# Two attention layers with experts: layer 0's attention front in another order, relative-position products of two lines, V's bias added later

### Which function is being tuned?

```python
def get_rel_pos(q_size, k_size, rel_pos):
    idx = jnp.arange(q_size)[:, None] - jnp.arange(k_size)[None, :] + (k_size - 1)
    return rel_pos[idx]
...
Rh = get_rel_pos(H, H, rel_pos_h)
Rw = get_rel_pos(W, W, rel_pos_w)
qr = q.reshape(B * NH, H, W, HD)
rel_h = jnp.einsum('bhwc,hkc->bhwk', qr, Rh)
rel_w = jnp.einsum('bhwc,wkc->bhwk', qr, Rw)
attn = jnp.einsum('bmd,bnd->bmn', q, k) * scale
attn = attn.reshape(B * NH, H, W, H, W)
attn = attn + rel_h[:, :, :, :, None] + rel_w[:, :, :, None, :]
...
p = jax.nn.softmax(attn, axis=-1)
o = jnp.einsum('bmn,bnd->bmd', p, v)
...
x = x + conv0(ln(x));  t = t + experts0(ln(t));  x = x + conv1(ln(x));  t = t + experts1(ln(t))
```

### What was edited?

In layer 0 PE now projects Q first, then K; the relative-position products follow at once, each over the moving columns of its own line and the next one (96 in place of 48; the second line's result is written over by the next product, and the last line of an axis stays at 48); then V, after `rest_landed` and after ACT has read banks 5 and 6 (`rel_half` 2); then 2 filler matmuls in place of 10, and the scores. `rel_psum` counts every 8 lines, so that ACT and DVE can start with each bank. In both layers V goes to bank 6 in place of bank 4, its bias is added by DVE after the maximum of head 2, the first `weigh` waits for it, and 4 filler matmuls (`KEEP_FIRST`, bank 5) stand between the scores of pair 1 and the first turn. SP issues Q's weights ahead of K's, and `rel_t` ahead of V's.

```diff
--- before.py
+++ after.py
@@ -61,7 +61,7 @@
 CONST_W = C_QK + 2 * 2 * HG
 SCRATCH = HG * TOK * 3 + (HB + TRING - 3) * TT * TOK
 
-KEEP_START, KEEP_SCORES, KEEP_ROUTE, KEEP_PLACE, KEEP_NORM = 12, (10, 7), 15, 3, 16
+KEEP_START, KEEP_SCORES, KEEP_FIRST, KEEP_ROUTE, KEEP_PLACE, KEEP_NORM = 12, (2, 7), 4, 15, 3, 16
 LN_EPS = [1e-6, 1e-5, 1e-6, 1e-5]
 
 
@@ -353,11 +353,11 @@
         def _(sp):
             sp.dma_start(x[:], x_in.rearrange("(t p) c -> p t c", p=P)).then_inc(x_landed, 16)
             sp.dma_start(const[:], const_in[:, 0:CONST_W]).then_inc(const_landed, 16)
+            sp.dma_start(att[0:CH, :, W_Q:W_K], weights[0][:, :, W_Q:W_K]).then_inc(q_landed, 16)
             sp.dma_start(att[0:CH, :, W_K:W_V], weights[0][:, :, W_K:W_V]).then_inc(k_landed, 16)
-            sp.dma_start(att[0:CH, :, W_Q:W_K], weights[0][:, :, W_Q:W_K]).then_inc(q_landed, 16)
+            sp.dma_start(rel_t[:], rel_in).then_inc(rel_landed, 16)
             sp.dma_start(att[0:CH, :, W_V:W_END], weights[0][:, :, W_V:W_END]).then_inc(rest_landed, 16)
             sp.dma_start(par[:], params).then_inc(par_landed, 16)
-            sp.dma_start(rel_t[:], rel_in).then_inc(rel_landed, 16)
             sp.dma_start(onehot[:], const_in[:, CONST_W:CONST_W + TOK]).then_inc(rel_landed, 16)
             sp.dma_start(bias1[:], bias1_in).then_inc(bias_landed, 16)
             sp.dma_start(bias2[0:E, :], bias2_in).then_inc(bias_landed, 16)
@@ -417,7 +417,7 @@
                         nc.gpsimd.tensor_tensor(k_lo[:, g], kT[:, g], k_hi[:, g].bitcast(F32), ALU.subtract).then_inc(k_split, 1)
                     if layer == 0:
                         for g in range(HG):
-                            pool.wait_ge(rel_ready, 2 * (g + 1))
+                            pool.wait_ge(rel_ready, HG + g + 1)
                             pool.wait_ge(rel_rounded, g + 1)
                             nc.gpsimd.tensor_tensor(rel_lo[:, g], relT[:, g], rel_hi[:, g].bitcast(F32), ALU.subtract).then_inc(rel_split, 1)
                 else:
@@ -500,8 +500,8 @@
                                          bias=bias_qk[:, layer, g:g + 1]).then_inc(done, 1)
                 if layer == 0:
 
-                    act.wait_ge(rel_psum, 1)
                     for half in range(2):
+                        act.wait_ge(rel_psum, half + 1)
                         rows = relT[:].rearrange("p g (r c) -> p r g c", c=GRID)[:, 8 * half:8 * half + 8]
                         nc.scalar.activation(rows, bank[5 + half][:, 0:HG * P].rearrange("p (r g c) -> p r g c", r=8, g=HG),
                                              ACT.Copy, scale=small[:, 1:2]).then_inc(rel_half, 1)
@@ -630,34 +630,38 @@
                         nc.vector.tensor_scalar(part[:, g, :], bank[g // 2][:, (g % 2) * TOK:(g % 2 + 1) * TOK],
                                                 bias_qk[:, layer, HG + g:HG + g + 1], SCALE,
                                                 ALU.add, ALU.mult).then_inc(done, 1)
+                def add_v():
+                    dve.wait_ge(v_psum, layer + 1)
+                    dve.wait_ge(par_landed, 16)
+                    for t in range(TT):
+                        nc.vector.tensor_tensor(v1[:, t, :, 0:HD], bank[6][:, t * C:(t + 1) * C].rearrange("p (h d) -> p h d", d=HD),
+                                                par[:, layer, B_V:B_V + C].rearrange("p (h d) -> p h d", d=HD), ALU.add).then_inc(v_ready, 1)
+
                 for g in range(HG):
 
                     dve.wait_ge(q_ready, HG * layer + g + 1)
                     dve.wait_ge(q_rounded, HG * layer + g + 1)
                     nc.vector.scalar_tensor_tensor(q_parts[:, g], q_round[:, g].bitcast(F32), small[:, 3:4], qT[:, g],
                                                    ALU.mult, ALU.add).then_inc(q_split, 1)
-                    if g == 0:
-                        dve.wait_ge(v_psum, layer + 1)
-                        dve.wait_ge(par_landed, 16)
-                        for t in range(TT):
-                            nc.vector.tensor_tensor(v1[:, t, :, 0:HD], bank[4][:, t * C:(t + 1) * C].rearrange("p (h d) -> p h d", d=HD),
-                                                    par[:, layer, B_V:B_V + C].rearrange("p (h d) -> p h d", d=HD), ALU.add).then_inc(v_ready, 1)
                 if layer == 0:
 
-                    dve.wait_ge(rel_psum, 2)
                     dve.wait_ge(rel_half, 2)
-                    for g in range(HG):
-                        for half, b in enumerate((7, 3)):
+                    for half, b in enumerate((7, 3)):
+                        dve.wait_ge(rel_psum, 3 + half)
+                        for g in range(HG):
                             cols = relT[:, g, :].rearrange("p (r c) -> p c r", c=GRID)[:, 8 * half:8 * half + 8]
                             new = bank[b][:, 0:HG * P].rearrange("p (c g r) -> p c g r", c=8, g=HG)[:, :, g]
                             nc.vector.scalar_tensor_tensor(cols, new, small[:, 2:3], cols, ALU.mult, ALU.add).then_inc(rel_ready, 1)
-                        dve.wait_ge(rel_ready, 2 * (g + 1))
-                        nc.vector.tensor_copy(rel_hi[:, g], relT[:, g]).then_inc(rel_rounded, 1)
+                            if half == 1:
+                                dve.wait_ge(rel_ready, HG + g + 1)
+                                nc.vector.tensor_copy(rel_hi[:, g], relT[:, g]).then_inc(rel_rounded, 1)
                 for h in range(HEADS + 2):
                     if h < HEADS:
                         dve.wait_ge(scores_psum, layer * HEADS + h + 1)
                         nc.vector.tensor_reduce(neg_max[:, h, :], bank[h % HB][:].rearrange("p (t k) -> p t k", t=TT),
                                                 AX_X, ALU.max, negate=True).then_inc(max_ready, 1)
+                    if h == 2:
+                        add_v()
                     if h >= 2 and not turned_by_act(layer * HEADS + h - 2):
                         head = layer * HEADS + h - 2
                         dve.wait_ge(probsT_psum, head + 1)
@@ -1006,6 +1010,8 @@
                 heads = range(layer * HEADS + g * HB, layer * HEADS + (g + 1) * HB)
                 for head in heads[-3:]:
                     wait_probsT(pe, head)
+                if g == 0:
+                    pe.wait_ge(v_ready, TT * (layer + 1))
                 if g >= 2:
                     pe.wait_ge(o_copied, HG * layer + g - 1)
                 for k in range(TT):
@@ -1017,25 +1023,23 @@
                             ins.then_inc(o_psum, 1)
 
             def attend(layer):
-                if layer == 0:
-                    pe.wait_ge(k_landed, 16)
-                else:
+                if layer == 1:
                     pe.wait_ge(att_landed, 16)
-                for g in range(HG):
-                    last = project(bank[g // 2][:, (g % 2) * TOK:(g % 2 + 1) * TOK],
-                                   W_K + g * P)
-                last.then_inc(k_psum, 1)
+                def project_k():
+                    for g in range(HG):
+                        last = project(bank[g // 2][:, (g % 2) * TOK:(g % 2 + 1) * TOK], W_K + g * P)
+                    last.then_inc(k_psum, 1)
+
+                def project_q():
+                    for g in range(HG):
+                        last = project(bank[2 + g // 2][:, (g % 2) * TOK:(g % 2 + 1) * TOK], W_Q + g * P)
+                    last.then_inc(q_psum, 1)
+
                 if layer == 0:
                     pe.wait_ge(q_landed, 16)
-                for g in range(HG):
-                    last = project(bank[2 + g // 2][:, (g % 2) * TOK:(g % 2 + 1) * TOK], W_Q + g * P)
-                last.then_inc(q_psum, 1)
-                if layer == 0:
-                    pe.wait_ge(rest_landed, 16)
-                for t in range(TT):
-                    last = project_tokens(bank[4][:, t * C:(t + 1) * C], t, slice(W_V, W_V + C))
-                last.then_inc(v_psum, 1)
-                if layer == 0:
+                    project_q()
+                    pe.wait_ge(k_landed, 16)
+                    project_k()
 
 
 
@@ -1049,9 +1053,19 @@
                                 pe.wait_ge(q_rounded, HG)
                             window = rel_t[:, axis, GRID - 1 - i:GRID - 1 - i + P]
                             at = (i % 8) * HG * GRID
-                            last = nc.tensor.matmul(bank[banks[i // 8]][:, at:at + HG * GRID], window, lines[:, i],
+                            wide = 1 if i + 1 == GRID else 2
+                            last = nc.tensor.matmul(bank[banks[i // 8]][:, at:at + wide * HG * GRID], window, lines[:, i:i + wide],
                                                     start=True, stop=True)
-                        last.then_inc(rel_psum, 1)
+                            if i % 8 == 7:
+                                last.then_inc(rel_psum, 1)
+                    pe.wait_ge(rest_landed, 16)
+                    pe.wait_ge(rel_half, 2)
+                else:
+                    project_k()
+                    project_q()
```

(5 more changed lines are left out.)

### What did one profiled run look like?

One profiled execution on the slowest core, in us unless ns is written; L12 is line 12 of the kernel. 1 busy time (PEld: TensorE's weight loads), 2 busy tenths in 40 slices (PEclk: granted clock), 3 DMA queues, 4 the chain that ended last, 5 costly groups with the idle time before them and its releaser, 6 DMA issues.

```text
span 242.5 us, 4306 instructions
## 1 busy us (share of the span) xinstructions
PE 222.1 (92%) x1608; PEld 200.1 (83%) x1608; DVE 110.5 (46%) x368; ACT 66.7 (27%) x193; POOL 41.0 (17%) x62
## 2 busy tenths in 40 slices
PE   7999899868999999999999989798785999999993
PEld 7799777557888999999999779566474999999992
DVE  2341687468722222222222326848488637433321
ACT  2031277413222222221212213566210022110110
POOL 4220300014970000000000023000034950000000
PEclk9996899997999999999999999859998899999999
DMA  6999999914000000000000002999400000500001
GB/s 167 378 433 426 433 446 438 412 29 127 0 3 0 0 3 1 3 0 0 3 0 0 7 3 78 433 418 428 206 0 1 1 3 0 195 3 0 0 3 39
DMA packets 4491, 31.04 MB, mean 128 GB/s; under 512 B 584, under 2 KB 2064, under 8 KB 2192
## 3 DMA queue, kind: packets, MB, share of 16 engines
q1 hardware_dynamic: 4464, 30.69, 32.0%
HBM read 30.50 MB, written 0.20 MB: 127 GB/s over the span
## 4 chain that ended last, share of the span: by engine, by line
PE 81%; DVE 8%; ACT 4%; POOL 4%; issue 3%; DVEq 0%; ACTq 0%; POOLq 0%
PE bank L1163 16%; PE bank L1150 12%; PE bank L1148 7%; PE bank L1152 7%; PE bank L932 6%; PE bank L1001 6%; PE bank L1171 5%; PE bank L956 4%; PE bank L1052 4%; PE bank L986 4%; PE bank L1013 3%; POOL scratch L443 3%; PE bank L1135 2%; PE bank L1180 1%; ACT scratch L520 1%
## 5 line engine op out<-in xcount | busy, mean ns | idle before, releaser
L1163 PE MATMUL bank<-w,scratch 128*96 128x192 f32 (+2 forms) x228 | 52.0, 330 | 0.0
L1150 PE MATMUL bank<-xe_lo,w 128*128 128x192 f32 (+3 forms) x168 | 43.3, 339 | 0.0
L766 DVE TENSOR_TENSOR scratch<-scratch,bank 128x96 f32<-128x96 f32 (+5 forms) x60 | 15.2, 253 | 53.4 <-ACT scratch L478 52.5
L1163 PEld LDWEIGHTS bank<-w,scratch 128*96 128x96 f32 (+2 forms) x228 | 30.7, 164 | 1.5 <-issue 0.3
L1148 PE MATMUL bank<-scratch,w 128*128 128x96 f32 (+3 forms) x168 | 30.7, 264 | 0.0
L478 ACT ACTIVATE scratch<-bank 128x96 f32<-128x96 f32 (+5 forms) x60 | 15.0, 250 | 55.5 <-PE bank L1152 55.5
L1148 PEld LDWEIGHTS bank<-scratch,w 128*128 128x128 f32 (+3 forms) x168 | 27.8, 185 | 2.7 <-issue 2.7
L1152 PE MATMUL bank<-scratch,w 128*128 128x96 f32 (+3 forms) x168 | 29.9, 259 | 0.0
L1152 PEld LDWEIGHTS bank<-scratch,w 128*128 128x128 f32 (+3 forms) x168 | 29.0, 185 | 0.4
L932 PE MATMUL bank<-ones 128*128 128x128 f32 x162 | 25.1, 323 | 1.4 <-POOL ones L391 1.4
L932 PEld LDWEIGHTS bank<-ones 128*128 128x128 f32 x162 | 24.1, 236 | 1.4 <-POOL ones L391 1.4
(11 more groups left out here) (163 smaller groups left out, 265.7 us busy)
## 6 DMA issues: line engine op xcount, KB each, us to landing
w<-experts_dram SPq DMA_DIRECT2D x9, 1152.0 KB, 12.2
w<-experts_dram SPq DMA_DIRECT2D x1, 3624.0 KB, 40.7
w<-experts_dram SPq DMA_DIRECT2D x1, 3024.0 KB, 32.8
w<-experts_dram SPq DMA_DIRECT2D x1, 2496.0 KB, 26.2
w<-experts_dram SPq DMA_DIRECT2D x1, 2016.0 KB, 20.7
w<-experts_dram SPq DMA_DIRECT2D x1, 1704.0 KB, 16.6
w<-experts_dram SPq DMA_DIRECT2D x1, 1416.0 KB, 12.0
w<-experts_dram SPq DMA_DIRECT2D x1, 1272.0 KB, 9.0
```

The lines of the kernel that those rows point to most:

```text
L766: nc.vector.tensor_tensor(hidden[0:m, n % RING, 0], silu_g[0:m, n % 2, :], up_bank(n)[0:m, 1], ALU.mult).then_inc(sems["hidden_vec"], 1)
L1150: nc.tensor.matmul(tile.rearrange("p u s -> p (u s)"), w0[:, begin + short:begin + short + m], lo.rearrange("p u s -> p (u s)"), start=Fal ...
L1163: ins = nc.tensor.matmul(y_bank(e)[0:SLOTS, 0:C], hidden[0:m, n % RING, u], w0[0:m, begin + at:begin + at + C], start=t == 0 and u == 0, s ...
```

### What were the times without the change?

| | us |
|---|---|
| runs of the kernel before | 250.05, 244.79, 244.36; median 244.79 |
| the profiled execution's own time | 244.58 |
| its span, first to last instruction | 242.5 |
| around the span | 2.1 |
| mean granted clock | 0.955 |

### What happened to the run time?

The edit saved 2.7% of the run time.

The changed kernel takes 238.21 us (median of 6 runs, 237.59 to 239.30); the ratio to the kernel before is 0.973, interval 0.9696 to 0.9764, against a forecast of 237.7 us in 235.0 to 241.8. The profiled execution takes 238.23 us, span 236.1, mean granted clock 0.972 in place of 0.955.

A forecast was written before the change was run, and what follows sets the result against it. PE was taken to bound the kernel, partly at half clock. From the profiled 244.6 us, minus 5.4 ahead of layer 0's scores, plus 0.3 for V's bias, minus 1.8 in layer 1's loop: 237.7 us, range 235.0 to 241.8 us.

The forecast's parts named there:

- Bound and order: Ahead of layer 0's scores: PE sets the time, products start at 12.68 us, filler and low parts end together; 5.4 us gained.
- The clock in the products: Layer 0's relative-position products: 96-column passes keep full clock, the main assumption; 2.1 us gained from the clock.
- Two lines a product: Layer 0's products: 64 passes of 96 columns at 0.11 us, 7.0 us in all; stride taken as free, at worst 3.3 us.
- rival D: Second axis of the products: strided columns cost at worst 3.3 us, 0.2 us a pass at full clock; 241.0 us, chance 0.10.
- the forecast's case: Whole kernel: full clock in products, no stride cost, no dip in layer 1's loop; 237.7 us, chance 0.60.
- its first one: Sign in the changed profile: products are 64 passes in about 7 us at full clock on both axes.
- Filler ahead of the first turn: Both attention loops: 8 passes, 0.9 us, fit PE's idle 1.15 and 1.68 us; cost nothing, at most 0.1 us.
- the clock in layer 1: Layer 1's attention loop: dense filler passes prevent the fall to half clock; 1.8 us gained, between 1.3 and 3.2 us.
- rival B: Layer 1's attention loop: its dip to half clock stays despite the added passes; 239.5 us, chance 0.14.
- V's bias: Both loops, behind the third maximum: first copy comes 0.15 us later per layer; 0.3 us lost, between 0 and 1.2 us.
- The rest: Everything outside the front and loops moves earlier unchanged; the gather's 1.55 us could go in layer 1 or come in layer 0.

The follow-up runs named there:

- reads in pairs: Changed kernel with the second axis read in pairs of neighbouring elements, output put in its place or left contiguous: 238.17 and 238.24 us, one execution each.
- the one with filler at the norm: Changed kernel with queries copied contiguous for the second axis, plus 4 filler matmuls behind each second norm's transposes: 238.23 us, ratio 0.977 to the kernel before.

### Why was the prediction right, and where it was not?

*Bound and order.* That TensorE alone carries the front, that the products can start where V stood, and that V, filler and the low parts end together behind them was right: with the products at 7.08 us the scores stand at 21.81 us (forecast 21.75).

*The clock in the products* held, as assumed. The experiment with 48 columns shows that this needed the width; without it the gain of the new order is nearly lost: 0.991 to the kernel before, where the filler alone has 0.993.

*"Two lines a product": the term that was mis-sized.* I took nothing for the stride, "since in all rows nothing distinguishes the axes", with 3.3 us as the upper bound. It is 0.05 us a pass, 1.6 us in all: rival D at half its price, added to the forecast's case. Of the signs that the prediction named, its first one, 64 passes in about 7 us, failed by this term, and the pace of the second axis lay halfway to D's 0.2 us. The rows at 48 columns could not show it: there a pass takes the weight load's 0.11 us whatever the layout. The rule in the Trainium skill, "Advanced Engine Details and Errata", section SBUF Cachelines, spoke against the choice and was right: reads in pairs took the pass from 0.16 to 0.12 us on average, and pass by pass to the contiguous 0.11 us where both elements lie in one line of 16 bytes and not at all where they lie in two. Where a bound from rows is open on one side and the Trainium skill points to that side, the value should have lain inside the bound and not at its end.

*Filler ahead of the first turn* hid in the idle time in both layers, and *the clock in layer 1* came out at 1.95 us for 1.8 forecast; rival B is excluded by the runs with and without the fillers. Their worth in layer 0 I had not seen: there the loop had no dip to lose in the trace of before, and without them the new kernel has one of 2.7 us.

*V's bias*: 0.3 us forecast, 0 measured. The additions just fill the time for which VectorE waited for TensorE's turn: the first copy follows them without idle time, 1.60 us after the first exponential, where it is 1.59 us with the bias early and 1.65 us in the kernel before. The 0.15 us that the prediction added per layer was not there.

*The rest* was taken as unchanged and gave 1.2 us at the router and gather, within the 1.6 us kept as an end; the end of the kernel took 0.7 us more, with the output's transfer. It lies between 4.15 and 5.24 us in the eleven profiles without the pause described below, and at 4.85 us in the kernel before with nothing but wide products, so it can't be put down to the new order.

So the total, 0.5 us off, is three errors that partly cancel: 1.6 us ahead of the scores, -0.5 us in the two loops and -0.5 us in the rest. The mechanism was right but for the stride; that the number came this close is luck.

### What carries over to other kernels?

Where a trace has TensorE without idle time and its clock still falls, look at how many columns a pass moves against its weight load: here passes widened with columns that are thrown away were free as long as the load covered them, and held the clock. Look then at the next gap behind it, for a clock that is held in one place pays only if the following stretch doesn't lose it: filler alone was worth 0.7%, width alone lost in the loop what it had won, and together they removed two dips, though in the old order even that came to 0.6% and only the new order with them to 2.7%. A cost that hides under a weight load shows only once the pass is widened, so read the layout of the moving operand before doubling it.

### What did the runs show that I had not expected?

The kernel before varies from 242.2 to 250.7 us over all runs made beside the experiments, with mean clocks from 0.928 to 0.970, the changed one from 237.59 to 239.30 us. That the dips of one kernel lie in different places in different runs would fit this, but each kernel has one trace, so it is not shown. A single time of such a kernel says little, and so does its mean clock: the slowest run of the changed kernel has 0.990, the fastest 0.973. Where a dip lies says more.

The three kernels with 1624 TensorE passes in place of 1608 had a pause within their last four passes, with no wait that the profile shows: 0.8 us ahead of the last one in the two that add the first filler to the kernel before, 1.3 us one pass earlier in the one with filler at the norm. None of the eleven others, with 1608 or 1592 passes, had it. Whether the number of passes is what counts was not tested.

A strided write of the matmul's result into PSUM, 48 columns apart, cost nothing beside the contiguous one (7.39 us both, one profile each). A cost smaller than what the weight load or the reads cover would not show there.
